# Gated cross-attention and a routed expert layer on one core: loops unrolled, values projected first, routing folded into the projections, four expert stages, rows and results taking turns

**Profiler page.** The page is one execution under the profiler, slowest core; times in us unless marked ns, Lnnn a source line. Parts: engine busy times, 40 slices in busy tenths (PEclk is TensorE's granted clock), DMA queues, the critical chain, the costliest instruction groups (busy, mean ns, idle before and its releaser), DMA issues.

```text
span 192.2 us, 4561 instructions
## 1 busy us (share of the span) xinstructions
PE 154.3 (80%) x1191; PEld 131.3 (68%) x1192; DVE 96.5 (50%) x466; ACT 93.4 (49%) x187; POOL 96.0 (50%) x135
## 2 busy tenths in 40 slices
PE   3867989898897978949760599999899999899920
PEld 1335568677575766938750599998798898798910
DVE  2334486878666777677640373443443434343210
ACT  2135689786784843245400445656444464354400
POOL 5345526086755757428477244546444444444540
PEclk9999999999999996555998599999999999999985
DMA  3499043163451821015333014011121212212000
GB/s 87 110 279 263 2 136 86 55 169 68 142 149 58 222 73 34 24 30 127 88 109 103 28 33 121 31 44 32 57 68 50 60 55 63 76 28 74 6 4 0
DMA packets 24771, 15.59 MB, mean 81 GB/s; under 512 B 7337, under 2 KB 22700, under 8 KB 24756
## 3 DMA queue, kind: packets, MB, share of 16 engines
q1 hardware_dynamic: 22484, 11.14, 22.7%
q0 software_dynamic: 2272, 4.27, 6.6%
HBM read 10.12 MB, written 5.73 MB: 82 GB/s over the span
## 4 chain that ended last, share of the span: by engine, by line
PE 58%; issue 14%; DVE 8%; ACT 5%; SPq 4%; DMA 3%; POOL 2%; another core or an unknown queue 1%; POOLq 1%; DVEq 0%; ACTq 0%
PE banks_o L1096 18%; PE bank_p L1049 10%; PE bank_q L1049 9%; PE bank_p L944 4%; PE bank_q L1018 3%; PE bank_xT L1042 2%; PE bank_m L988 2%; ACT xn L524 2%; PE bank_xT L944 2%; DMA br_sb<-in_L_ffn_br_dram 2%; PE bank_m L1042 2%; DVE x L694 1%; PE banks_o L996 1%; POOL rows L460 1%
## 5 line engine op out<-in xcount | busy, mean ns | idle before, releaser
L486 POOL DMA_INDIRECT out_dram<-tok x39 | 38.7, 991 | 44.0 <-DVE tok L892 38.2
L1096 PE MATMUL banks_o<-w_sb,hT 128*128 x312 | 42.5, 280 | 8.2 <-issue 8.1
L1096 PEld LDWEIGHTS banks_o<-w_sb,hT 128*128 128x128 f32 x312 | 38.8, 195 | 8.7 <-issue 8.6
L465 POOL DMA_INDIRECT scratch<-rows,row_at x32 | 31.6, 988 | 10.9 <-issue 7.6
L892 DVE SCALAR_TENSOR_TENSOR tok<-banks_o,tok 128x128 f32<-128x128 f32 x39 | 13.7, 350 | 37.5 <-PE banks_o L1096 26.8
L596 ACT ACTIVATE hT<-bank_p 128x512 f32<-128x512 f32 x19 | 11.4, 598 | 33.7 <-PE bank_p L1049 12.2
L508 ACT COPY w_now<-w_sb 128x512 f32 x39 | 23.7, 611 | 2.3 <-issue 2.3
L1049 PE MATMUL bank_q<-toknT,w_now 128*128 128x128 f32 x160 | 22.2, 283 | 0.0
L1049 PE MATMUL bank_p<-toknT,w_now 128*128 128x128 f32 x152 | 21.8, 289 | 0.0
L1049 PEld LDWEIGHTS bank_p<-toknT,w_now 128*128 128x128 f32 x152 | 19.9, 204 | 0.6 <-issue 0.3
L1049 PEld LDWEIGHTS bank_q<-toknT,w_now 128*128 128x128 f32 x160 | 20.2, 198 | 0.1
(11 more groups left out here) (155 smaller groups left out, 246.7 us busy)
## 6 DMA issues: line engine op xcount, KB each, us to landing
w_sb<-in_L_ffn_W_dram SPq DMA_DIRECT2D x16, 256.0 KB
tok<-scratch SPq DMA_DIRECT2D x39, 66.0 KB, 1.7
x_all<-in_x_dram SPq DMA_DIRECT2D x3, 512.0 KB, 6.4
ctx<-in_ctx_dram SPq DMA_DIRECT2D x8, 128.0 KB
out_dram<-tok POOLq DMA_INDIRECT x39, 2.4
scratch<-pad_rows SPq DMA_DIRECT2D x8, 66.0 KB
x_all<-in_x_dram SPq DMA_DIRECT2D x2, 256.0 KB, 3.0
scratch<-rows,row_at POOLq DMA_INDIRECT x32
```

The lines of the kernel that those rows point to most:

```text
L465: nc.gpsimd.indirect_dma_start(out=scratch, out_offset=bass.IndirectOffsetOnAxis(ap=row_at[:, g * GT + t:g * GT + t + 1], axis=0), in_=row ...
L486: nc.gpsimd.indirect_dma_start(out=out_tok, out_offset=bass.IndirectOffsetOnAxis(ap=tok[v][:, TOKEN:ROW].bitcast(I32), axis=0), in_=tok[v] ...
L1096: last = nc.tensor.matmul(y_ps[u % 2], hT[u % 2][:, c * P:(c + 1) * P], w2_sb[:, bass.ds(at + c * D, D)], start=(c == 0), stop=(c == FC - 1))
```

**Timings so far.**

| what | value |
|---|---|
| median of three runs | 196.79 us (196.43 to 196.88) |
| span of the profiled execution | 192.2 us, 4561 instructions |
| the median less the span | 4.6 us |
| busy: PE, DVE, ACT, POOL | 154.3, 96.5, 93.4, 96.0 us |
| granted PE clock | full, but for 4 slices of 40 at half after 74 us |
| DMA | 15.59 MB, mean 81 GB/s |

**Computes.**

```python
q = _layernorm(x) @ Wq + bq                        # x (64, 64, 128)
k, v = ctx @ Wk + bk, ctx @ Wv + bv                # ctx (64, 64, 64)
attn = softmax(q @ k.T)                            # per sequence
x = x + tanh(g_xattn) * (attn @ v)
h = _layernorm(x)
route = sigmoid(h @ Wr + br)                       # 8 experts
max_prob, max_ind = max(route), argmax(route)      # per token
y = gelu(h @ W1[e]) @ W2[e]  for e = max_ind       # 128 -> 512 -> 128, exact gelu
x = x + tanh(g_ffn) * max_prob * y
```

**Modification.** The kernel is written anew on the same data layout; nearly every line differs.

- No loops: all groups and tiles are written out, and semaphores count without credits.
- Attention: values V = ctx Wv (times the gate, with a column of ones) are computed directly (`project_values`), and `attend` multiplies each sequence's transposed exponentials, 64 keys by 64 queries, with its values. `mix`, its copy and x2's transposes are gone. Scores of all four tiles are 128 x 64, the row maximum is taken negated and given to ACT's exponential as a bias, so no shift.
- Routing is linear in x and in the attention's output, so Wr is folded into eight extra columns of the projection of x (`transpose_route`, `route_x`) and eight of wvg; the residual adds 136 columns and yields x2 and raw logits together. `route`, x2's copies and the copy of x2 into `rows` are gone.
- x is normalised on DVE for groups 0 and 1 (one tile on ACT) and on POOL for groups 2 to 7.
- ACT's queue issues nine small weight DMAs at the start; SP issues x, ctx and Wq, then W1 and W2 in one DMA each.
- One guard DMA into all regions' heads, issued early, in place of eight pads and a spare; tiles of the last stage that would run past the rows are shifted back, and the rows that they repeat are masked (`find_last_rows`, `shift_last_tiles`, `mask_repeats`).
- Four stages of expert tiles: 5 after three groups, 9 after four, 17 after six, 39 after eight. 39 row buffers, four deep up to gelu.
- Routing of groups 5, 6 and 7 is placed on DVE between the first tiles; logits' exponentials of groups 6 and 7 come on ACT ahead of the fourth gelu.
- POOL issues rows of groups 0 to 5, then results 0 to 7 and the eight rows of groups 6 and 7 in turns, then results 8 to 38.

```diff
-    FIRST_GROUPS, FIRST_LOOPS = NG - 3, 2
-    FIRST_TILES = FIRST_LOOPS * RING
+    STAGES = [(NG - 5, 5), (NG - 4, 9), (NG - 2, 17), (NG, FFN_TILES)]
+    BATCHES = [(0, 0, 5), (1, 5, 4), (2, 9, 4), (2, 13, 4), (3, 17, 6), (3, 23, 6), (3, 29, 5), (3, 34, 5)]
...
-            def mix(g, p):
...
-                for t in range(GT):
-                    last = nc.tensor.matmul(bank_m[0:KA, t * P:(t + 1) * P], ctx_sb[p][:, t, :],
-                                            probsT[p][:, t * P:(t + 1) * P], start=True, stop=True)
+            def project_values(g):
+                pe.wait_ge(ctxT_copied, g + 1)
+                after(pe, v_copied, g - 1)
+                for p in range(GT // 2):
+                    for b in range(2):
+                        last = nc.tensor.matmul(v_ps[:, p, b, :], ctxT[g % 3][:, p, b, :, :].rearrange("c t k -> c (t k)"),
+                                                wvg_sb[:], start=True, stop=True)
...
-            def attend(g, p):
...
-                for t in range(GT):
-                    last = nc.tensor.matmul(o_ps[:, t // 2, t % 2, :], mixT[p][:, t * P:(t + 1) * P], wvg_sb[:],
-                                            start=True, stop=True)
...
+            def attend(g):
+                pe.wait_ge(probsT_copied, g + 1)
+                pe.wait_ge(v_copied, g + 1)
+                after(pe, x2_ready, g - 1)
+                for p in range(GT // 2):
+                    for t, b in ((0, 0), (1, 1), (0, 1), (1, 0)):
+                        keys, queries = slice(t * S, t * S + S), slice(b * S, b * S + S)
+                        last = nc.tensor.matmul(o_ps[queries, t, p, :], probsT[g % 2][keys, p, queries],
+                                                values[g % 2][keys, 2 * p + b, :], start=True, stop=True)
...
+            def residual(g, t):
...
+                return nc.vector.scalar_tensor_tensor(
+                    out=rows[:, at, 0:XW], in0=o_ps[:, t % 2, t // 2, 0:XW], scalar=inv_sum[:, t % 2, t // 2, :],
+                    in1=x_all[:, at, :], op0=ALU.mult, op1=ALU.add)
...
         @block.sync
...
-                sp.dma_start(scratch[bass.ds(at, P), :], pad_rows[:]).then_inc(pads_written, 16)
+            sp.dma_start(scratch.rearrange("(e r) c -> r e c", r=REGION)[0:P, :, :],
+                         pad_rows[:].unsqueeze(1).broadcast_to([P, E, ROW])).then_inc(guards_written, 16)
+            for s in range(len(STAGES)):
+                sp.wait_ge(table_ready, s + 1)
+                sp.wait_ge(scattered[s], 16 * GT * STAGE_OF_GROUP.count(s))
...
         @block.gpsimd
...
-            scatter_rows(NG - 2, range(GT))
-            scatter_rows(NG - 1, range(GT))
-            tiles(pool, scatter_tile)
+            for g, first in ((NG - 2, 0), (NG - 1, GT)):
+                for t in range(GT):
+                    scatter_tile(first + t)
+                    pool.wait_ge(placed, g + 1)
+                    scatter_rows(g, t)
+            for j in range(2 * GT, FFN_TILES):
+                scatter_tile(j)
...
         @block.scalar
...
+            for j in range(FFN_TILES):
+                if j == 3:
+                    exp_logits(NG - 2)
+                    exp_logits(NG - 1)
+                gelu(j)
+                if j + DEEP < FFN_TILES:
+                    copy_w1(j + DEEP)
...
         @block.vector
...
+            choose_and_stats(NG - 3, NG - 1)
+            for j in range(FFN_TILES):
+                residual2(j)
+                for n in range(j + lead(j), j + 1 + lead(j + 1)):
+                    copy_transposed(n + 1)
+                    normalise_tile(n + 2)
+                if j == 0:
+                    scale_logits(NG - 2)
+                    place_of_group(NG - 3)
...
+                if j == 2:
+                    choose_and_stats(NG - 2, -1)
+                if j == 3:
+                    choose_and_stats(NG - 1, -1)
+                if j == 4:
+                    place_of_group(NG - 2)
+                    place_rows(NG - 2)
...
```

More of the change, by code:

```diff
@@ L121, in attention_moe @@
[L121 to L126, removed]
+        ctxT = [sb(f"ctxT_{i}", [KA, GT // 2, 2, 2, S]) for i in range(3)]
+        qT = [sb(f"qT_{i}", [QR, GT * P]) for i in range(2)]
@@ L421, in _ @@
+            rstd1(0)
             pool.wait_ge(zeroed, 2)
@@ L679, in route_logits, with place_rows, scale_logits, bias_logits @@
+            def place_rows(g):
+                dve.wait_ge(place_done, g + 1)
+                with nc.allow_low_precision(reason="whole numbers below 2**24 are exact"):
+                    nc.vector.tensor_reduce(row_at[:, group(g)], place_of[:], AX.X, ALU.add).then_inc(placed, 1)
+            def scale_logits(g):
+                dve.wait_ge(rstd2_ready, g + 1)
+                nc.vector.tensor_tensor(scaled[:], rows[:, group(g), 0:E], column(g, RSTD).broadcast_to(wide), ALU.mult
                                         ).then_inc(scaled_done, 1)
+            def bias_logits(g):
@@ L799, in _ @@
-            table = [0]
+                if stats:
+                    dve.wait_ge(aggregated2, s + 1)
+                    nc.vector.tensor_scalar(column(s, RSTD), column(s, RSTD), LN_EPS, None, ALU.add
+                                            ).then_inc(ln2_stats, 1)
+                if chooses:
+                    dve.wait_ge(routing, done + 7)
+                    after(dve, prefix_done, c - 1)
+                    nc.vector.tensor_tensor(so_far[(c + 1) % 2][:], so_far[c % 2][:], group_sum[:], ALU.add
+                                            ).then_inc(onehot_ready, 1)
@@ new lines, in transpose_route, with count_groups @@
+            def transpose_route(g):
+                pe.wait_ge(qT_copied, g + 1)
+                for t in range(GT):
+                    last = nc.tensor.transpose(l1_ps[:, t, :], qT[g % 2][WR_AT:QR, t * P:(t + 1) * P],
+                                               ident[WR_AT:QR, WR_AT:QR])
+                last.then_inc(routeT_done, 1)
+            def count_groups(s):
+                groups = STAGES[s][0]
+                pe.wait_ge(onehot_ready, groups)
+                nc.tensor.matmul(cnt_ps[s], ones_b[:], so_far[groups % 2][:], start=True, stop=True
+                                 ).then_inc(counts_done, 1)
@@ L1114, in _, with experts_of @@
-            tiles(pe, tile, iteration=experts_of)
+            w_regs = [[pe.alloc_register(f"w{k}_{m}") for m in range(RING)] for k in range(2)]
+            w_at = {}
+            def experts_of(i):
+                stage, first, n = BATCHES[i]
+                pe.wait_ge(table_ready, stage + 1)
+                pe.reg_load(w_regs[i % 2][0:n], weights_at[0:1, first:first + n])
+                for u, r in enumerate(w_regs[i % 2][0:n]):
+                    w_at[first + u] = pe.snap(r, min_val=0, max_val=(E - 1) * F)
@@ new lines, in down @@
+            def down(j):
+                pe.wait_ge(gelu_done, j + 1)
+                after(pe, y_added, j - 2)
+                for c in range(FC):
+                    last = nc.tensor.matmul(y_ps[j % 2], hT[j % DEEP][:, c * P:(c + 1) * P],
+                                            w2_sb[:, bass.ds(w_at[j] + c * D, D)], start=(c == 0), stop=(c == FC - 1))
+                last.then_inc(y_done, 1)
+            pe.wait_ge(ident_ready, 1)
+            keep_busy(6)
+            pe.wait_ge(fold_w_in, 16 * 4)
```

1557 lines of the change are left out of this document (816 added, 741 removed).

**Effect.** Run time went down by 9.9%.

The changed kernel takes 178.42 us (median of four runs, 176.02 to 180.68) against 196.61 for the kernel before beside it. Executions of both kernels show a faster and a slower state, and the ratios here compare runs in the faster one alone: 0.901 (95% interval 0.894 to 0.909). Forecast were 176.0, in 164 to 188. The profiled run took 177.57 with a span of 175.5, so 2.1 us lie around the span. Around the span of the kernel before lies as much (a later run of it took 194.72 with a span of 192.5); the 4.6 listed for it came of a median and a span of different executions.

A forecast was written before the change was run, and what follows sets the result against it. PE was taken to lead the old kernel, with 58% of the chain. First down 79.0, plus 38.3 to tile 17, 41.8 for 22 tiles, 2.2 filling, 1.5 clock, 8.6 end and 4.6 around the span: 176.0 us, range 164 to 188.

The forecast's parts named there:

- The start, costed at nothing: Kernel start: no gain, first scores at 17.0 and second near 24.2, though 15.7 was possible but for DVE's statistics.
- The group's step of 6.9: Attention: each group takes 6.9 us instead of 7.37, so scores of group 7 start at 65.6.
- the loop as I drew it: Attention: logits' exp, choose and statistics, prefix, place and row maximum, scores' exp and copies, across engines, 6.9 us a group.
- the 1.5 taken: Attention on PE: eight attend matmuls a group cost 1.5 us, between 1.2 overlapping in pairs and 2.4 serial.
- POOL just fits: Attention: POOL's row scatters and power sum to 6.2 us a group, within the 6.9 us period.
- rival D: Attention: PE's thinner work is granted 1.2 GHz throughout, 32 us more, 208 us in all; chance 0.04.
- The last group: End of attention: 13.4 us from group 7's scores to the last residual, where it took 12.3.
- t0: Start of the expert tiles: the first down matmul, forecast at 79.0 rather than 91.93.
- Routing between the tiles: First expert tiles: DVE's routing of groups 5 to 7 gives group 6's rows their places 15.5 us after the first down.
- The hole ahead of tile 17: Expert tiles: PE stands some 4 us waiting for rows that POOL issues in turns with results, and the clock falls.
- rival E: Expert tiles keep their holes, 5.5 us more, up to 10 more if a stop returns: 182 to 190; chance 0.12.
- The Trainium skill's 2.66 us for a switch of tables: ACT before group 6's choosing: a table switch including a 1.38 us drain could delay places up to 1.4 us, sum 177.4.

The follow-up runs named there:

- experiment 9: Changed kernel with group 6 and 7 rows before most results, 384-column memset pauses behind POOL's indirect DMAs, attention's too, and powers moved earlier: 164.75 us, ratio 0.843.
- experiment 10: Changed kernel with group 6 and 7 rows before most results and 384-column memset pauses behind POOL's indirect DMAs from group 5 on: 163.42 us, ratio 0.835.
- experiment 12: Kernel before the change, with a 512-column memset behind each of the 12 row DMAs of groups 5 to 7: 193.65 us, ratio 0.991.

**Why the prediction was right, and where it wasn't.**

The time came out 1.6 us from the forecast in the profiled run (177.57 for 176.0) by luck: an attention forecast 8.0 us too long and 2.5 us too many around the span nearly cancelled a stop of 12.2 us that the forecast did not have.

*The start, costed at nothing*, was 5 us too late: first scores at 12.31 for 17.0, second at 19.04 for 24.2. I had seen that 15.7 was possible and then held it back by DVE's statistics. These took their place ahead of the first row maximum as I said, but what stands ahead of them ran earlier: PE's first transposition of a weight at 4.42 for 6.45, that of the normalised x at 7.03 for 11.70. Which of the changes at the start won how much, no run separates.

*The group's step of 6.9* was 38.65 / 6 = 6.44 on average, but no step is near that: 4.83, 4.83, 6.86, 8.40, 9.02 and 4.71. The one step that has the loop as I drew it, and no disturbance, is 6.86 (fourth to fifth scores, 28.70 to 35.56). The two steps before it, without routing yet, take 4.83: there PE bounds it, and the term that was mis-sized is attend, 0.70 us measured for the 1.5 taken and below my lower bound of 1.2 (the row at 18.41), so the 64 by 64 pieces overlapped more than two by two. The two steps after it take 8.40 and 9.02, for reasons that I had priced at nothing. "POOL just fits" was wrong in its order: DVE's scaling of logits waited 3.08 us for a power behind three row DMAs. PE's signals came late there too, by the 1.4 and 2.5 us that experiment 9's expectation names. And the clock: rival D came in part, as the granted 0.81 of 24 to 66 shows, and value projections between 46 and 48 took 2.03 us where they take 1.10 at the other level. DVE's wait:

```profile
41.86 0.19 DVE L648 TENSOR_TENSOR scaled<-rows 128x32 f32<-128x32 f32 x1 [3.08 <-POOL rows L383]
```

*The last group*, 13.4: 57.69 to 71.04 is 13.35. With the start and the steps, t0 is 71.0 for 79.0, 8.0 us of error.

*Routing between the tiles*: places of group 6 at t0 + 15.5 forecast, 86.19 or t0 + 15.15 measured; last row issued at t0 + 33.3 forecast, 104.39 or t0 + 33.35 measured. Both terms held to within 0.4 us, though the waits that led there were in part hold-ups of PE's signals (the fourth residual starts 2.9 us after its down) and not DVE's work alone. The places of group 6:

```profile
86.00 0.19 DVE L644 TENSOR_REDUCE row_at<-place_of 128x4 int32<-128x32 f32 x1
```

*The hole ahead of tile 17* is the step that failed. PE was to have done 17 tiles at t0 + 34.5 and to wait 4 us for rows. It stopped at the tenth tile instead, where ACT learned of the tenth up 13.9 us late and PE stood idle for 10.4 of the 12.6 us from 92.54 to 105.12, and when it came to tile 17 no engine waited for rows. This is rival E's stop, to which I gave 0.12 and a wrong ground (loop and pads, which are gone): the unfinished business of the earlier trace rows stood in the trace beside POOL's row DMAs, and I read the neighbours of the wrong engine. From t0 to the last matmul it took 96.0 us for the forecast 83.8; in experiment 10, without the stop, 79.9. The rest agrees: 1.9 us a tile, and 8.5 us from the last matmul to the end for 8.6. Together -8.0 + 12.2 - 0.1, and -2.5 for what lies around the span (2.1, where 196.79 - 192.2 had made 4.6), are the 1.6.

*The Trainium skill's 2.66 us for a switch of tables* ("ScalarE: Activation LUTs", "What ACT_TABLE_LOAD costs") is seen in its first part alone: ACT's exponential ends at 76.56, the load takes 1.28 us from 76.58 on, and the gelu behind it starts at 77.87; this trace shows no drain. *The Trainium skill's rule on code* ("Runtime: NRT & Kernel Launch", "Instruction fetch mechanics"), that it is fetched ahead in sequence and that a branch out of what is fetched stalls, didn't decide: the unrolled program has the stop too, and moving ACT's code did not move it.

What stays open: by which path PE's signals are held up, and why PE's so much more than others'. The runs show when it happens, not where. Nor do they part the issuing by POOL from the number of rows that each DMA moves, which no run changed. And every run here that lists a span and a clock was profiled; whether the stop is as long without the profiler is not shown.

**What to carry over.**

Before a stop is put down to "remote" or "issue", look at what every engine does in just that time, those that seem unconcerned first: here an off-path POOL decided both kernels. In these runs, indirect DMAs issued by POOL 1.3 us apart held up PE's signals by up to 16 us, and the shortest pause tried that was enough gave POOL 0.3 us of something else to do between two of them: with the rows ahead of the results, 0.835 of the kernel before for 0.901 (163.4 and 178.4 us, on two chips). And a forecast that comes out right is checked term by term all the same.

**What the runs showed that I had not expected.**

PE's signals come up to 16 us late while POOL issues indirect DMAs at a pitch of 1.26 to 1.30 us, up to 4.8 at 1.46, and nearly on time at 1.57 or more. Other engines are touched far less, but not left alone: SP's pad writes were slowed (experiment 12), and in the changed kernel DVE once learned of its own step, ended at 59.82, only at 60.52, behind four row DMAs of POOL:

```profile
60.52 0.20 DVE L724 TENSOR_REDUCE group_sum<-onehot 128x8 f32<-128x32 bf16 x1 [0.43 <-DVE onehot L715]
```

Eight matmuls of 64 by 64 into 137 columns took 0.70 us where four of 128 rows by 129 columns took 1.14. A normalisation of 128 by 128 on POOL took 0.45 us a tile in the page's groups, DVE's in the expert tiles 0.34:

```profile
L861 DVE TENSOR_SCALAR tokn<-tok 128x128 f32<-128x128 f32 x39 | 13.2, 340 | 0.0
L349 POOL TENSOR_SCALAR xn<-x_all,mv 128x128 f32<-128x128 f32 x24 | 10.4, 448 | 0.0
```
